# First tokens and first piece of weights in halves on two DMA queues, the other pieces on one queue after the tokens

### Which function is being tuned?

```python
x = x + attn_a(layernorm(x), w_q, w_k, w_v, w_o)      # x: 16 x 256 x 128, f32; 16 heads of 64
x = x + ffn(layernorm(x), Wr, Wg, Wu, Wd, Sg, Su, Sd)
x = x + attn_b(layernorm(x), Wq, Wk, Wv, Wpost)
x = x + ffn(layernorm(x), Wr, Wg, Wu, Wd, Sg, Su, Sd)

def attn_a(x, w_q, w_k, w_v, w_o):
    q, k, v = (einsum('bsd,hqd->bhsq', x, w) for w in (w_q, w_k, w_v))
    weights = softmax(where(causal, -inf, q @ k.T) / sqrt(64))
    return einsum('bsf,df->bsd', concat_heads(weights @ v), w_o)
```

### What was edited?

The first tokens were already loaded in two halves of 64 rows, one on the queue of SyncE and one on that of ScalarE; that stays. Piece 0 is now loaded in such halves too, each right behind the half of the tokens on its queue. SyncE then waits until both halves of the tokens have landed, and asks for pieces 1, 4, 5, 2, 3 and the second batch's tokens, in this order. ScalarE asks for no other piece. Who reads piece 0 waits for both halves.

```diff
+        UPPER, LOWER = slice(0, DH), slice(DH, P)
-        def load_piece(eng, j):
-            eng.dma_start(piece(raw_w, j), piece(attn_a, j)).then_inc(loaded_a[j], 16)
+        def load_piece(eng, j, rows):
+            cols = slice(j * 512, (j + 1) * 512)
+            eng.dma_start(raw_w[rows, cols], attn_a[rows, cols]).then_inc(loaded_a[j], 16)
+
+        def load_first(eng, rows):
+            eng.dma_start(x_flat[rows, 0:TILES * P], x_in[0, rows, :]).then_inc(loaded_x[0], 16)
+            load_piece(eng, 0, rows)
+
+        def piece_ready(eng, j):
+            eng.wait_ge(loaded_a[j], 16 if j else 2 * 16)
...
         @block.sync
         def _(eng):
-            eng.dma_start(x_flat[0:DH, 0:TILES * P], x_in[0, 0:DH, :]).then_inc(loaded_x[0], 16)
-            for j in (4, 5, 3):
-                load_piece(eng, j)
+            load_first(eng, UPPER)
+            eng.wait_ge(loaded_x[0], 2 * 16)
+            for j in (1, 4, 5, 2, 3):
+                load_piece(eng, j, slice(0, P))
             eng.dma_start(x_flat[:, TILES * P:2 * TILES * P], x_in[1]).then_inc(loaded_x[1], 16)
...
         @block.scalar
         def _(eng):
-            eng.dma_start(x_flat[DH:P, 0:TILES * P], x_in[0, DH:P, :]).then_inc(loaded_x[0], 16)
-            for j in (0, 1, 2):
-                load_piece(eng, j)
+            load_first(eng, LOWER)
...
             def first_high(j):
-                eng.wait_ge(loaded_a[j], 16)
+                piece_ready(eng, j)
```

More of the change, by code:

```diff
@@ L688, in qk @@
                     if n < PLAIN:
-                        eng.wait_ge(loaded_a[p // 2], 16)
+                        piece_ready(eng, p // 2)
                         last = eng.matmul(bank[:, w * SEQ:(w + 1) * SEQ], pair_of(raw_w, 0, w, p), xt_full,
```

### What did one profiled run look like?

How to read it: one execution, slowest core, us unless ns; L and a number is a source line. 1 busy time by engine, 2 the same in 40 slices (tenths; PEclk the granted TensorE clock), 3 DMA queues, 4 the chain that set the end, 5 groups by cost and what they waited for, 6 DMA issues and landing times.

```text
span 193.7 us, 4934 instructions; the slowest of 8 cores (188.0 to 193.7 us)
## 1 busy us (share of the span) xinstructions
PE 183.8 (95%) x1592; PEld 161.5 (83%) x1592; DVE 146.3 (76%) x512; ACT 132.4 (68%) x423; POOL 90.2 (47%) x135
## 2 busy tenths in 40 slices
PE   6499999999999999899999999999999999999974
PEld 6388799787988898899889898879799687999964
DVE  1138988579999885678979999998687996366652
ACT  3259998999996684104899666899996776442420
POOL 2111674854889471520028966543943940114051
PEclk9969999999999999999999999999999999999999
DMA  4821274652000009000081000000000000350450
GB/s 107 194 78 31 84 245 116 215 133 99 3 2 3 0 3 219 3 0 3 3 199 21 2 5 0 0 3 0 3 2 3 0 2 0 101 123 3 105 142 27
DMA packets 4039, 11.05 MB, mean 57 GB/s; under 512 B 752, under 2 KB 1328, under 8 KB 3888
## 3 DMA queue, kind: packets, MB, share of 16 engines
q1 hardware_dynamic: 3504, 9.91, 19.2%
q10 hardware_dynamic: 512, 0.85, 1.7%
HBM read 10.43 MB, written 0.33 MB: 56 GB/s over the span
## 4 chain that ended last, share of the span: by engine, by line
PE 70%; DMA 11%; issue 6%; POOL 5%; DVE 4%; ACT 2%; SPq 1%; ACTq 0%; POOLq 0%; DVEq 0%
PE bank L739 12%; PE bank L725 12%; PE bank L752 11%; PE bank L713 10%; PE bank L644 7%; PE bank L646 7%; PE bank L645 7%; DMA cw_wide<-cw_kept 5%; DMA raw_w<-in_attn_a 4%; PE bank L690 3%; POOL probs L504 2%; POOL raw_e L407 2%; DMA cw_kept<-cw_rows 2%; DVE raw_e L992 1%; PE bank L666 1%
## 5 line engine op out<-in xcount | busy, mean ns | idle before, releaser
L504 POOL TENSOR_TENSOR probs<-probs,rec 128x512 f32<-128x512 f32 x32 | 33.1, 1053 | 30.4 <-DVE rec L905 30.2
L509 POOL TENSOR_TENSOR probs<-probs,rec 128x128 f32<-128x128 f32 x64 | 32.9, 544 | 23.0 <-DVE rec L905 23.0
L912 DVE COPY probs_t<-bank 128x384 f32<-128x384 f32 (+1 forms) x64 | 38.1, 613 | 4.1 <-PE bank L725 4.1
L584 ACT ACTIVATE probs<-bank,negmax 128x256 f32<-128x256 f32 x64 | 29.7, 485 | 6.1 <-DVE negmax L890 6.0
L725 PE MATMUL bank<-ident,probs 128*128 128x128 f32 x224 | 31.6, 276 | 0.3 <-POOL probs L504 0.3
L584 ACT ACTIVATE probs<-probs,negmax 128x128 f32<-128x128 f32 x64 | 28.3, 450 | 1.5 <-DVE negmax L898 1.4
L725 PEld LDWEIGHTS bank<-ident,probs 128*128 128x128 f32 x224 | 24.9, 140 | 3.7 <-issue 1.9
L739 PE MATMUL bank<-probs_t,values 128*64 128x256 f32 (+1 forms) x256 | 26.4, 356 | 0.0
L739 PEld LDWEIGHTS bank<-probs_t,values 128*64 128x64 f32 x256 | 16.7, 137 | 8.0 <-issue 0.8
L890 DVE TENSOR_REDUCE negmax<-bank 128x2 f32<-128x512 f32 x32 | 21.1, 682 | 2.4 <-PE bank L713 2.3
L407 POOL TENSOR_TENSOR raw_e<-cw_wide,raw_e 128x256 f32<-128x256 f32 x16 | 12.6, 793 | 20.2 <-DMA cw_wide<-cw_kept 13.4
(11 more groups left out here) (104 smaller groups left out, 426.0 us busy)
## 6 DMA issues: line engine op xcount, KB each, us to landing
cw_wide<-cw_kept SPq DMA_DIRECT2D x16, 256.0 KB, 5.4
raw_w<-in_attn_b SPq DMA_DIRECT2D x3, 512.0 KB, 5.8
raw_e<-in_experts SPq DMA_DIRECT2D x1, 1152.0 KB, 6.5
raw_w<-in_attn_a SPq DMA_DIRECT2D x3, 256.0 KB, 7.3
raw_w<-in_attn_a ACTq DMA_DIRECT2D x3, 256.0 KB, 8.0
raw_e<-in_experts SPq DMA_DIRECT2D x1, 576.0 KB, 5.1
raw_o<-in_attn_a SPq DMA_DIRECT2D x1, 512.0 KB, 4.0
raw_o<-in_attn_b SPq DMA_DIRECT2D x1, 512.0 KB, 6.0
```

The lines of the kernel that those rows point to most:

```text
L504: last = eng.tensor_tensor(probs[:, h % PROBS, :, :], probs[:, h % PROBS, :, :], rec[:, h % PROBS, :].unsqueeze(2).to_broadcast([P, TILES, ...
L509: last = eng.tensor_tensor(part, part, rec[:, h % PROBS, t:t + 1].to_broadcast([P, (t + 1) * P]), ALU.mult)
L584: last = eng.activation(probs[:, h % PROBS, t, 0:keys], scored, ACT.Exp, scale=-1.0 if causal else 1.0, bias=negmax[:, h % PROBS, t:t + 1] ...
L912: eng.tensor_copy(probs_t[:, h % TURNS, 0:cols], bank_of("turn", h)[:, 0:cols]).then_inc(turn_taken, 1)
```

### How fast was the old version?

| what | value |
|---|---|
| time, median of 5 runs | 200.24 us (194.12 to 212.2) |
| time of the profiled execution | 195.5 us |
| its span, slowest core | 193.7 us (cores from 188.0 to 193.7) |
| busy: TensorE, VectorE, ScalarE, GpSimd | 95%, 76%, 68%, 47% |
| chain that ended last, TensorE | 70% |
| chain that ended last, DMA | 11% (4% of it pieces of the first weights) |
| first six pieces, issue to landing, median | 7.3 us on the queue of SyncE, 8.0 us on that of ScalarE |

### What was expected?

TensorE was taken as bounded at the start by the load of piece 0, then by its clock. The 5.7 us between cores 1 and 3, less 0.5 to 1, gave about 5 us gained: 195.0 us, range 189.5 to 199.5.

### Did it help?

Change in run time: +10.2%.

The changed kernel takes 213.97 us (median of 6 runs, 212.33 to 216.01) against 198.95 for the kernel before (10 runs, 194.12 to 213.12). The ratio is 1.102, with a 95% interval of 1.083 to 1.121: 10% slower. It leaves out executions in which one die ran behind the other; over all executions the two medians stand at 1.075.

A forecast was written before the change was run, and what follows sets the result against it.

The forecast's parts named there:

- TensorE was held up by piece 0 and then by its clock: First projections, core 1: begin at 9.50 us after waiting for piece 0, then 16 matmuls take 5.36 us against 3.72.
- piece 0 would land before 6.7 us on all cores: Load at the start: matmuls then begin near 7.0 us, 2.5 earlier than on core 1, and 1.6 of slow clock goes.
- later pieces would cost 0.5 to 1 us: Loads after piece 0: asked for about 2.3 us later, last used at 12 to 13; perhaps 0.5 to 1 us lost.
- From there TensorE is busy to the end, so the gain should last: After the later pieces: TensorE stays busy, keeping a gain of about 5 us, 2.6%, on the slowest core.
- the sum that read the 188.0 us of core 3: Whole kernel: gain about the distance of core 1 (193.7 us) and core 3 (188.0), 5.7 less 0.5 to 1.
- The gain itself: Whole kernel, slowest core: about 5 us, 2.6%; chance of faster by over 2% was 0.61.
- The way to the other side that was named: Before the scores: pieces 4, 5, 2 come 2 to 3 us late, clock falls, about 203 us; slower by over 2%: 0.06.

### Why was the prediction wrong?

Below, a pair is cores (0,1), (2,3), (4,5) or (6,7) of the chip, and it fell when the mean granted clock of its cores is below 0.90.

The main cause of the measured outcome: once the change makes both cores of a pair start their first projections early and at full speed, the granted TensorE clock of both falls to 0.81 of full speed for about 160 us. In the 15 executions of the changed kernel with each core on record this happened to 49 of 60 pairs, and no execution was without such a pair; a core that fell takes 207 to 215 us, one that did not 189 to 195. In 33 executions of the kernel before it happened to 15 of 132 pairs. With the first 24 transposes, which fill time and feed nothing, taken out of the changed kernel, so that TensorE comes to the projections at the lower clock, no pair fell in 40 and the kernel took 196.5 us, as the kernel before (ratio 1.005, 0.999 to 1.011). With zero tokens on one core of each pair no pair fell in 16 and the kernel took 195.2 us; with zero tokens on as many cores, but on both of a pair, all 8 pairs with real tokens fell and it took 214.2 (on another chip).

Point by point:

- That TensorE was held up by piece 0 and then by its clock on the slow starters of the kernel before was right: 2.7 us of idle time, and 5.36 us instead of 3.72 for the same 16 matmuls.
- That piece 0 would land before 6.7 us on all cores, and the projections begin near 7.0, was nearly right. ScalarE had the piece between 4.8 and 6.7 us on seven cores and at 7.35 on one; the projections began at 6.9 to 8.3 us.
- That later pieces would cost 0.5 to 1 us was too little where it showed, on cores 2 and 3. On core 2 TensorE waited 0.26 us for piece 1 and 0.62 ahead of the scores, and the 32 matmuls of the scores took 3.54 us instead of 2.89 at the same clock. From the first projection to the second group of scores it needed 13.39 us, and core 3 before 11.74: 1.65 us more. Core 2 ended at 189.6 us.
- The step that failed was "From there TensorE is busy to the end, so the gain should last", with the sum that read the 188.0 us of core 3, the fastest before, as what every core would reach at full clock. A span that one core reaches while its neighbour is late was taken for one that all reach at once, and a busy TensorE for one that keeps its clock. Before, core 3 ran at full clock while core 2, its partner, was late and at half clock: core 2's projections began at 9.1 us against 7.2, its scores at 14.4 against 10.8. The change took away the 2 us of delay and with it the stagger, and the fallen cores end some 20 us later. Core 6 shows it best: it began its projections at 7.81 us and its scores at 11.46 before and after the change, kept its clock beside a core 7 that came 2.3 us later, and fell beside one that came at 7.69.
- The gain itself was also set too high. With the tokens times zero, where all cores started at full speed and no pair fell, the changed kernel took 195.3 us; the kernel before took 196.6 on the same chip (median of the 14 executions in which no pair fell). That is 1.3 us, not 5. With zero tokens on one core of each pair it was 195.2 against 200.1, but with only 3 such executions of the kernel before. Even without the fall, cores of the changed kernel took 188.6 to 195.1 us, and not 188.0.
- The way to the other side that was named (late pieces, idle TensorE, clock at its lower level, 203 us) was also not what happened: the cores that fell had no such pause, and fell to a third level; cores 2 and 3, which did wait ahead of their scores, kept 1.00.

Could the profile have warned? It could, by its cores, though none of them fell in the traced execution: in each of the pairs (2,3), (4,5) and (6,7) one core began its projections at 7.2 to 7.8 us and the other at 9.1 to 10.1. And one of the five times before was 212.2 us, 9% above the lowest, a size that 2 us of waiting for a load cannot make. In the 33 executions with a record of each core, the 14 with a fallen pair took 211.8 to 219.3 us and the others 194.2 to 200.3. For the kernel before, on the first chip (span in us and mean clock of cores 0 to 7):

```
194.21 us: 192/0.99 188/1.00 191/0.99 188/1.00 188/1.00 192/0.99 188/1.00 192/0.99
212.22 us: 210/0.86 208/0.85 187/1.00 193/0.98 191/0.99 189/1.00 187/1.00 192/0.99
```

Of the 117 pairs of the kernel before that did not fall, 93 had exactly one core with a mean clock below 0.995, and 21 had two. Only 3 had none. In the profiled execution that mark stood on exactly the five cores that began late and at half clock. It is not a sure one: in the kernel with the tokens times zero 11 of 40 pairs show it as well, and a dip near the end can make it: with zero tokens on the odd cores, core 0 started at full clock, had 0.88 behind 180 us, and a mean of 0.991.

The Trainium skill, page "TensorE: Matmul & The Clock Gate", section "Seeing it yourself", tells of a peak-current limiter that takes TensorE to 13/16 of its clock, 1.95 GHz, under dense matmuls, and says that all-zero operands do not trip it. The level (0.81) and the dependence on data agree with the runs here, but for one pair with zero tokens that fell (its weights were not zero). The page has it take the whole die once a third core of it is busy. The measurement differs and decides: here two cores of a die with real tokens sufficed when they were a pair (the other two ran the same matmuls on zero tokens), cores 2 and 3 stayed at 1.00 in the same execution of the changed kernel in which 0 and 1 fell, and in 104 falls the two cores of a pair always fell together.

The Trainium skill, page "Trainium Architecture — The Big Picture", section "The hierarchy (trn2)", lists such two cores as a unit of their own, with an HBM stack in common. The pairing of the falls agrees with it. So would the see-saw of the loads before (by that mark one core of a pair early and the other late, in 93 of 117 pairs); that the shared stack makes the see-saw was not tested.

What stays open: why full speed of both cores from the start sets the fall off, and the same full-speed work from 14 us on, after a start at half clock, does not. A rival to the clock of the start is the time of the first scores, and how densely TensorE works up to them. In the profiled executions all fallen cores began their scores at 10.6 to 11.5 us. Two pairs with real tokens had both cores at full clock from the start and kept it, and they began their scores at 11.9 to 13.0 us after short pauses. The runs do not part the two, and neither is the whole rule: with the first projections held back until piece 3, they began at 11.4 to 12.5 us and partly at half clock in the profiled execution, and still 2 of 20 pairs fell in another one. Nor did a run delay one core of a pair alone, so that the stagger protected the kernel before rests on the comparison of the two kernels, and how far apart the starts have to be is not known. Why the clock comes back between 174 and 176 us, on core 6 while TensorE is busy without a gap, is open too. Only conditions were shown, not the rule behind them.

### What carries over to other kernels?

When cores run one program, a fast core in the profile may have kept its clock because its neighbour is late; look at the cores in pairs, and at the highest of the times before, before its span is taken as the goal for all. An improvement that lines up the cores' dense matmuls at full clock can cost far more than it removes: here 2 us of waiting went, and cores that fell took some 20 us longer. So filling TensorE's idle time at the start to keep its clock up is to be measured together with the start that follows; without the filling, the new order of loads cost nothing (ratio 1.005) and gained nothing.

### What did the runs show of the hardware that was not expected?

- A third level of TensorE's clock, granted clock 0.81, held for about 160 us (from 12 to 175 us on core 6 of the changed kernel), always on both cores of (0,1), (2,3), (4,5) or (6,7): 104 pairs fell, no core alone.
- It depends on the operands: with tokens times zero, at the same starts, none of 40 pairs fell. With zero tokens on some cores only, 1 of 26 pairs with zero tokens on both cores fell.
- Chips differ. The kernel before had a fallen pair in 5 of 19 executions on the first chip, in 5 of 7 on the second and in 4 of 7 on the third; its medians there were 197.3, 212.3 and 211.9 us. A comparison of its times across chips would have shown a 15 us difference where nothing was changed.
- Without the first transposes TensorE idled to 5.8 us, and the profile prints a granted clock of 1.00 while 16 matmuls take 6.11 us instead of 3.72. There the durations are to be believed and not the clock.
